# Cross-attention values as three products of high and low parts in five of eight head groups

### What does this kernel compute?

```python
def _gqa(q, k, v):
    scale = 1.0 / np.sqrt(q.shape[-1])
    scores = jnp.einsum('bsghd,btgd->bghst', q, k) * scale
    p = jax.nn.softmax(scores, axis=-1)
    return jnp.einsum('bghst,btgd->bsghd', p, v)
...
kvx = jnp.einsum('bsi,oi->bso', cond, w_kv_x)
kx, vx = jnp.split(kvx, 2, axis=-1)
kx = _ln(kx.reshape(b, sc, g, d), kxln_w, kxln_b)
vx = vx.reshape(b, sc, g, d)
xout = _gqa(qx, kx, vx).reshape(b, s, nh * d)
```

### What does the change do?

In groups 2 to 6, ScalarE still copies the projected values and the turned probabilities out of PSUM, now rounded to fp32r as the high part; VectorE then subtracts that part from what is in PSUM, and this gives the low part and releases the banks in ScalarE's place (`values_low`, `probs_low`). `cross_values` calls `three` on the parts. Groups 0, 1 and 7 keep the fp32 product. The squares `kx_sq` have one buffer in place of two, and several buffers share space with others.

```diff
     with ExitStack() as ctx:
         sb = lambda name, shape, dt=F32: ctx.enter_context(nc.sbuf_tensor(name, shape, dt))
         pair = lambda name, shape: tuple(sb(f"{name}_{n}", shape, F32R) for n in ("hi", "lo"))
+        def two_types(name, shape):
+
+            with nc.sbuf_tensor(name + "_f32", shape, F32) as full:
+                pass
+            return full, sb(name, shape, F32R)
+
         w = wb["w"]
         xq_own, xq_all = sb("xq_own", [P, 2, KD, P], F32R), sb("xq_all", [P, 2, KD, T], F32R)
-        v0_raw, v0 = sb("v0_raw", [P, KD, P]), pair("v0", [P, KD, P])
         wp_raw, wp = sb("wp_raw", [P, 4, D]), pair("wp", [P, 4, D])
         qk_raw, qk_self, q_full, q = sb("qk_raw", [P, 2, 6, P]), sb("qk_self", [P, 4 * P]), sb("q_full", [P, 2 * P]), pair("q", [P, 2 * P])
         vs = sb("v_self", [P, 2, TT, P])
-        kx_raw, kx_sq = sb("kx_raw", [P, CT, P]), [sb(f"kx_sq{i}", [P, UNIT, P]) for i in range(2)]
+        kx_raw, kx_sq = sb("kx_raw", [P, CT, P]), sb("kx_sq", [P, UNIT, P])
         kx = pair("kx", [P, CPAD])
-        vx = [sb(f"vx{i}", [P, CT, P]) for i in range(2)]
+        vx_full, vx_hi = zip(*(two_types(f"vx{i}", [P, CT, P]) for i in range(2)))
+        vx = [(vx_hi[i], sb(f"vx{i}_lo", [P, CT, P], F32R)) for i in range(2)]
         probs_s, probs_x = sb("probs_self", [P, HPG, T]), sb("probs_cross", [P, HPG, CTX])
-        sT, pT = sb("sT", [P, TT, 2 * P]), [sb(f"pT{i}", [P, UNIT, 2 * P]) for i in range(2)]
+        sT = sb("sT", [P, TT, 2 * P])
+        pT_full, pT_hi = zip(*(two_types(f"pT{i}", [P, UNIT, 2 * P]) for i in range(2)))
+        spare_full, spare = two_types("pT1_lo", [P, UNIT, 2 * P])
+        pT = [(pT_hi[0], sb("pT0_lo", [P, UNIT, 2 * P], F32R)), (pT_hi[1], spare)]
         diag, rsum_rows = sb("rsum_diag", [P, 2 * HPG, P], F32R), sb("rsum_rows", [P, HPG * P])
         smx_parts, ones_r = sb("smx_parts", [P, 2 * HPG], F32R), sb("ones_r", [P, P], F32R)
         ys, es, yx, ex = (sb(n, [P, 2 * P], BF16) for n in ("y_self", "e_self", "y_cross", "e_cross"))
-        wide_s, wide_x = sb("wide_self", [P, 2 * P]), sb("wide_cross", [P, 2 * P])
+        wide_s, wide_x = x_res[:, 0], x_res[:, 1]
+        v0_raw, *v0 = (flat(z)[:, i * 2 * P:(i + 1) * 2 * P].rearrange("p (k d) -> p k d", k=KD) for i, z in enumerate((spare_full, spare, spare)))
+
+        in_parts = lambda g: 2 <= g < GROUPS - 1
         cat_s, cat_x = [sb(f"cat_self{i}", [P, 2 * P], F32R) for i in range(2)], sb("cat_cross", [P, 2 * P], F32R)
         ident, neg_half, to_integer, from_integer = (const[n] for n in ("ident", "neg_half", "to_integer", "from_integer"))
         ln, inv_smooth, pscale = sb("ln_params", [P, 8]), sb("inv_smooth", [P, GROUPS, 4]), sb("pscale", [P, 2])
...
                 n, r = unit_rows(m)
                 t0, ps = UNIT * m, x_view(f, m, *unit_rows(m))
 
-                if UNITS * f + m >= 2:
-                    act.wait_ge(s["x_summed"], UNITS * f + m - 1)
-                act.activation(kx_sq[m % 2][0:r, 0:n], ps[:, :, 0:P], ACT.Square).then_inc(s["x_squared"], 1)
+                if UNITS * f + m >= 1:
+                    act.wait_ge(s["x_summed"], UNITS * f + m)
+                act.activation(kx_sq[0:r, 0:n], ps[:, :, 0:P], ACT.Square).then_inc(s["x_squared"], 1)
+                if in_parts(f):
+                    act.activation(vx[f % 2][0][0:r, t0:t0 + n], ps[:, :, P:], ACT.Copy)
+                    act.activation(kx_raw[0:r, t0:t0 + n], ps[:, :, 0:P], ACT.Copy).then_inc(s["x_copied"], 1)
+                    return
                 act.activation(kx_raw[0:r, t0:t0 + n], ps[:, :, 0:P], ACT.Copy).then_inc(s["x_copied"], 1)
-                sl.release(act.activation(vx[f % 2][0:r, t0:t0 + n], ps[:, :, P:], ACT.Copy), "X", f, m)
+                sl.release(act.activation(vx_full[f % 2][0:r, t0:t0 + n], ps[:, :, P:], ACT.Copy), "X", f, m)
 
             def inputs_rounded():
 
...
 
                 n, r = unit_rows(m)
                 sl.wait_full(act, "T", g, m)
-                sl.release(act.activation(pT[m % 2][0:r, 0:n].rearrange("p t n -> p (t n)"), flat(at("T", g, m))[0:r, 0:n * 2 * P], ACT.Copy), "T", g, m)
+                out = (pT_hi if in_parts(g) else pT_full)[m % 2][0:r, 0:n].rearrange("p t n -> p (t n)")
+                if in_parts(g):
+                    act.activation(out, flat(at("T", g, m))[0:r, 0:n * 2 * P], ACT.Copy).then_inc(s["pT_hi"], 1)
+                else:
+                    sl.release(act.activation(out, flat(at("T", g, m))[0:r, 0:n * 2 * P], ACT.Copy), "T", g, m)
 
             def output_weights(g):
 
...
                 n, r = unit_rows(m)
                 t0 = UNIT * m
                 dve.wait_ge(s["x_squared"], UNITS * f + m + 1)
-                dve.tensor_reduce(ssq[0:r, t0:t0 + n], kx_sq[m % 2][0:r, 0:n], AX.X, ALU.add).then_inc(s["x_summed"], 1)
+                dve.tensor_reduce(ssq[0:r, t0:t0 + n], kx_sq[0:r, 0:n], AX.X, ALU.add).then_inc(s["x_summed"], 1)
                 if m % 2:
                     x_variance(f, m // 2)
+
+            def values_low(f, m):
+                n, r = unit_rows(m)
+                t0 = UNIT * m
+                dve.wait_ge(s["x_copied"], UNITS * f + m + 1)
+                sl.release(dve.tensor_tensor(vx[f % 2][1][0:r, t0:t0 + n], x_view(f, m, n, r)[:, :, P:], vx[f % 2][0][0:r, t0:t0 + n].bitcast(F32), ALU.subtract), "X", f, m)
+
+            def probs_low(g, m):
+                n, r = unit_rows(m)
+                dve.wait_ge(s["pT_hi"], UNITS * (g - 2) + (1, 2, 4, 3)[m])
+                hi, lo = (z[0:r, 0:n].rearrange("p t n -> p (t n)") for z in pT[m % 2])
+                sl.release(dve.tensor_tensor(lo, flat(at("T", g, m))[0:r, 0:n * 2 * P], hi.bitcast(F32), ALU.subtract), "T", g, m)
 
             def x_normed(f, i):
                 dve.wait_ge(s["x_copied"], UNITS * f + 2 * i + 2)
...
             x_stats(1, 3)
             for g in range(GROUPS):
                 f, more, project = g + 1, g + 1 < GROUPS, 0 < g < GROUPS - 1
+                if in_parts(g - 1):
+                    probs_low(g - 1, 3)
+                    probs_low(g - 1, 2)
                 if g:
                     self_max(g)
                 row_max(g, 0, 0)
...
                     output_added(g - 1)
                 if project:
                     x_stats(f, 0)
+                    if in_parts(f):
+                        values_low(f, 0)
                 if f + 1 < GROUPS:
                     centre_group(dve, wb, f + 1)
+                if in_parts(g):
+                    probs_low(g, 0)
                 if project:
                     x_stats(f, 1)
+                    if in_parts(f):
+                        values_low(f, 1)
                 if g == FF_SUMMED:
                     ternary_scale()
                 if project:
                     x_normed(f, 0)
+                if in_parts(g):
+                    probs_low(g, 1)
+                if project:
                     x_stats(f, 2)
+                    if in_parts(f):
+                        values_low(f, 2)
                     x_stats(f, 3)
+                    if in_parts(f):
+                        values_low(f, 3)
                 if project:
                     x_split(f, 0)
                     x_normed(f, 1)
...
                     pe.wait_ge(s["rows_copied"], g + 1)
                 for i, t in enumerate(unit_tiles(m)):
                     r = rows_of(t)
-                    last = pe.matmul(at("OX", g)[:, 0, 0:2 * P], vx[g % 2][0:r, t], pT[m % 2][0:r, i], start=t == 0, stop=t == CT - 1)
+                    out, values, probs = at("OX", g)[:, 0, 0:2 * P], tuple(z[0:r, t] for z in vx[g % 2]), tuple(z[0:r, i] for z in pT[m % 2])
+                    if in_parts(g):
+                        last = three(pe, out, values, probs, t == 0, t == CT - 1)
+                    else:
+                        last = pe.matmul(out, vx_full[g % 2][0:r, t], pT_full[m % 2][0:r, i], start=t == 0, stop=t == CT - 1)
                 if m == UNITS - 1:
                     sl.filled(last, "OX", g)
 
```

More of the change, by code:

```diff
@@ L797, in attention_two @@
                  "rounded_s rounded_x rounded_v part_ready own_ready hT_ready y_ready rounded ff_in ff_abs ff_inv ff_wide "
-                 "ff_done had_in had_copied first_qk v0_step")
+                 "ff_done had_in first_qk v0_step pT_hi")
         s = {n: sem("b_" + n) for n in names.split()}
@@ L875, in _ @@
         def _(sp):
-            sp.dma_start(v0_raw[:], dram["w_first_value"]).then_inc(s["consts_in"], 16)
+            sp.dma_start(v0_raw, dram["w_first_value"]).then_inc(s["consts_in"], 16)
             sp.dma_start(own[:], dram["own_tile"]).then_inc(s["own_in"], 16)
@@ L928, in first_value_weights @@
                 pool.wait_ge(s["v0_step"], 1)
-                pool.tensor_copy(flat(v0[0]), flat(v0_raw)).then_inc(s["v0_step"], 1)
+                pool.tensor_copy(v0[0], v0_raw).then_inc(s["v0_step"], 1)
                 pool.wait_ge(s["v0_step"], 2)
```

(10 more changed lines are left out.)

### What does the profiler show before the change?

One profiled execution on the slowest core, in us unless ns is written; L12 is line 12 of the kernel. 1 busy time (PEld: TensorE's weight loads), 2 busy tenths in 40 slices (PEclk: granted clock), 3 DMA queues, 4 the chain that ended last, 5 costly groups with the idle time before them and its releaser, 6 DMA issues. The chain is left out here.

```text
span 408.9 us, 6924 instructions; the slowest of 8 cores (407.2 to 408.9 us)
## 1 busy us (share of the span) xinstructions
PE 370.2 (91%) x2594; PEld 344.7 (84%) x2594; DVE 273.6 (67%) x603; ACT 250.6 (61%) x449; POOL 225.8 (55%) x214
## 2 busy tenths in 40 slices
PE   1998899999787788899999999999999999988794
PEld 1988788898687677799999999999999999978773
DVE  2175776879667788848668669669669566553554
ACT  3436346373323754887797797787978988574032
POOL 2434848667514376566666666666576566632130
PEclk9999999999899899999999999999999999998998
DMA  7840271611002204004205107001321310010000
GB/s 211 253 156 0 95 283 41 209 50 53 0 2 77 95 0 192 15 2 142 117 1 204 56 0 238 22 0 54 134 79 47 128 38 16 2 51 2 0 2 13
DMA packets 7520, 31.47 MB, mean 77 GB/s; under 512 B 2112, under 2 KB 2368, under 8 KB 5184
## 3 DMA queue, kind: packets, MB, share of 16 engines
q1 hardware_dynamic: 7488, 31.04, 22.2%
HBM read 30.90 MB, written 0.13 MB: 76 GB/s over the span
## 5 line engine op out<-in xcount | busy, mean ns | idle before, releaser
L139 PE MATMUL b_slot<-wb_hi,ctx_features_hi 128*128 128x256 f32 (+1 forms) x208 | 62.1, 298 | 2.1 <-ACT v_self L1041 1.1
L140 PE MATMUL b_slot<-wb_lo,ctx_features_hi 128*128 128x256 f32 (+1 forms) x208 | 58.6, 282 | 0.0
L141 PE MATMUL b_slot<-wb_hi,ctx_features_lo 128*128 128x256 f32 (+1 forms) x208 | 58.2, 280 | 0.0
L1600 PE MATMUL b_slot<-pT,vx 128*128 128x256 f32 (+1 forms) x208 | 50.4, 381 | 0.2 <-ACT pT L1101 0.2
L744 POOL TENSOR_TENSOR wb_lo<-wb_raw,wb_hi 128x512 fp32r<-128x512 f32 (+1 forms) x16 | 39.4, 2464 | 17.2 <-DVE q_lo L1282 7.6
L1600 PEld LDWEIGHTS b_slot<-pT,vx 128*128 128x128 f32 (+1 forms) x208 | 38.5, 192 | 4.3 <-ACT pT L1101 0.5
L1294 DVE TENSOR_REDUCE mxp<-b_slot 128x1 f32<-128x800 f32 (+1 forms) x32 | 31.0, 987 | 15.9 <-PE b_slot L141 15.8
L139 PEld LDWEIGHTS b_slot<-wb_hi,ctx_features_hi 128*128 128x128 f32 (+1 forms) x208 | 38.5, 185 | 2.8 <-ACT v_self L1041 1.2
L1086 ACT ACTIVATE probs_cross<-b_slot,mxx 128x800 f32<-128x800 f32 (+1 forms) x32 | 29.4, 925 | 17.5 <-DVE mxx L1298 17.1
L140 PEld LDWEIGHTS b_slot<-wb_lo,ctx_features_hi 128*128 128x128 f32 (+1 forms) x208 | 38.3, 184 | 0.6
L141 PEld LDWEIGHTS b_slot<-wb_hi,ctx_features_lo 128*128 128x128 f32 (+1 forms) x208 | 38.5, 185 | 0.0
(11 more groups left out here) (325 smaller groups left out, 1152.7 us busy)
## 6 DMA issues: line engine op xcount, KB each, us to landing
wb_raw<-dram_w_group SPq DMA_DIRECT2D x8, 1024.0 KB, 9.4
vg_raw<-dram_abc_vg SPq DMA_DIRECT2D x4, 1024.0 KB, 7.6
wp_raw<-dram_w_proj SPq DMA_DIRECT2D x8, 512.0 KB, 4.5
sqk_raw<-dram_abc_sqk SPq DMA_DIRECT2D x3, 768.0 KB, 5.8
wo_raw<-dram_abc_wo SPq DMA_DIRECT2D x4, 512.0 KB, 4.8
ff_raw<-dram_w_gate SPq DMA_DIRECT2D x2, 1024.0 KB, 6.9
ff_raw<-dram_w_up SPq DMA_DIRECT2D x2, 1024.0 KB, 7.1
ff_raw<-dram_w_down SPq DMA_DIRECT2D x2, 1024.0 KB, 6.8
```

The lines of the kernel that those rows point to most:

```text
L139: pe.matmul(out, lh, rh, start=first, stop=False, **kw)
L140: pe.matmul(out, lh, rl, start=False, stop=False, **kw)
L141: return pe.matmul(out, ll, rh, start=False, stop=last, **kw)
L1600: last = pe.matmul(at("OX", g)[:, 0, 0:2 * P], vx[g % 2][0:r, t], pT[m % 2][0:r, i], start=t == 0, stop=t == CT - 1)
```

### How long did it take before?

| | before |
|---|---|
| median of 3 runs | 411.18 us (411.01 to 411.76) |
| the profiled execution's own time | 410.69 us |
| its span, slowest core (core 6) | 408.9 us |
| TensorE busy | 370.2 us (91%) |
| TensorE weight loads busy | 344.7 us (84%) |
| VectorE busy | 273.6 us (67%) |
| ScalarE busy | 250.6 us (61%) |
| GpSimd busy | 225.8 us (55%) |
| mean granted TensorE clock, all cores | 0.982 to 0.985 |

### What happened to the run time?

The kernel now needs 3.7% more time.

The changed kernel takes 426.36 us (median of 4 runs, 426.09 to 427.7) where the kernel before takes 411.37 us (411.01 to 411.76). The ratio is 1.0368, with a 95% interval of 1.0347 to 1.0389: 15 us slower, and above the range of the prediction.

What follows compares the result with a forecast made beforehand. TensorE set the pace before; with VectorE's 28 us of work and about 3 us of waits, a group takes some 31.3 us. Four groups losing about 1.6 us each give 411.2 + 6.4 = 417.6; predicted 417.5 us, range 411 to 424.

Steps and rivals of the forecast that it cites:

- the lone buffer: ScalarE has one buffer of squares where it had two; listed among what TensorE feels through PSUM, with no size of its own.
- TensorE's saving, 4.6 to 5 us: Cross values: three products of parts take 0.36 us against 0.43 us, saving 0.07 us a tile, 13 tiles in five groups.
- VectorE's side of a group: In each group, subtractions add about 5.8 us to 22 us; VectorE works 28 us, plus about 3 us of waits.
- three waits: VectorE's waits for GpSimd's root, the turned keys and their second half: 1.55, 1.27 and 0.90 us before, about 3 us left.
- A loss of 1.6 us in a full group: Each of the four groups with both additions, values and probabilities, loses about 1.6 us, a group taking some 31.3 us.
- The ends of the stretch: The group before the four, with values only, loses a little; the last, with probabilities only, gains about as much back.
- The banks: A PSUM bank pair is given back only after VectorE's queued subtraction, the first probabilities behind the centring of weights; TensorE feels it.

### Why was the prediction wrong?

The sign was right, and so was the place of the main loss, VectorE's list. The size was not: 417.5 us was forecast, with a range up to 424, and 426.36 us came, against 411.37 us before. The loss of 15 us has two causes, each shown by a run of its own. Lengths of turns of the loop are read on VectorE; the five turns named below all have subtractions of the probabilities, four of them also of the values.

- **The main cause: low parts on VectorE, about 10.2 us.** With two buffers of squares given back, the changed kernel still took 421.86 us, 1.0249 times the kernel before. The five turns took 157.7 us there, 147.5 us before. With the subtractions left out they took 145.8 us, with subtractions of one column, which release the banks at the same places, 150.0 us. So the three products bring 1.7 us, the release of banks in VectorE's turn costs 4.3 us, and the time of the subtractions costs 7.6 us. The buffers that share space did so in all these kernels, so they are not the cause.
- **The second cause: one buffer of squares, 4.7 us.** This edit alone, made in the kernel before, made it 1.0114 times as long (1.0092 to 1.0137). The loss falls once, ahead of the first group: ScalarE's fourth square waited 4.8 us until VectorE, whose list had the statistics of the first queries in between, had summed the third. TensorE began its next projections 3.0 us later for it, and ran them in part at a lower granted clock (0.50 to 0.68 over 5 us, where it was 0.91 to 1.00). The prediction named the lone buffer among the things that TensorE would feel, but gave it no term, and looked for it in the groups, where it costs next to nothing (147.49 us for five turns with and without it; 0.2 us in the changed kernel). This is the largest step that failed, 4.7 of the 8.9 us that were missing: an edit made beside the change was not followed through the part of the program ahead of the loop.

Point by point:

- *TensorE's saving, 4.6 to 5 us: mis-sized in effect.* A product of parts does follow after 0.12 us, so three cost 0.35 us where an fp32 product took 0.43 us. The Trainium skill, "FP8 and Floating Point Precision", section "TensorE Precision Notes", says that true fp32 takes four passes through the array; the trace about agrees, 0.43 / 0.12 is 3.6. But only 1.7 us of the saving reached the time with the subtractions left out: a turn took 29.15 us on average where it had taken 29.5 us, not the 28.5 us that the whole saving would leave. TensorE then waited about 0.2 us a turn for normed keys from VectorE and 0.2 us for the self probabilities from GpSimd, where its timeline shows no wait before the change. So other engines' paths were nearly as long as TensorE's work: TensorE busy throughout was taken for TensorE alone being the bound.
- *VectorE's side of a group, 28 us of work and 3 us of waits: two errors that partly cancelled.* The forecast put 5.8 us of subtractions on top of 22 us of work, and counted three waits as left, 3 us in all. The subtractions were as long as counted, 1.22 us at 1,024 and 0.69 us at 512 columns. But VectorE's busy time in a turn rose by 4.7 us, from 21.50 to 26.22 us, as others of its operations took less in the new order (a multiplication in the centring of the weights 0.42 us in place of 1.59). Its idle time was 5.7 us, not 3: the three waits came to 0.95, 0.99 and 0.89 us, but two waits for the scores (0.83 and 1.27 us) had no term, and short gaps make the rest. So it is partly luck that the sum, 31.3 us, came near the 31.9 us that were measured.
- *A loss of 1.6 us in a full group: too small.* A group took 31.9 us against a mean of 29.5 us in the same turns before: 2.4 us lost. (The forecast's own lengths, 31.3 and 29.77 us, differ by 1.5 us, and four such groups lose 6.1 us where 6.4 was added.) TensorE fell behind with VectorE: its self scores, which stand ahead of the scores that VectorE waited for, waited 0.62 us themselves for the bank of the last probabilities.
- *The ends of the stretch: taken to cancel, they cost 0.6 us.* The turn with low parts of the values alone was to lose a little and lost nothing (29.59 us, before 29.60). The one with those of the probabilities alone was to win about as much back and lost 0.6 us (30.28 us, before 29.66).
- *The banks: a part only.* TensorE did wait for the bank of the first probabilities, as forecast, about 1.1 us a group. With this bank released ahead of the centring of the weights that wait was gone, and the kernel was 2.2 us slower still: TensorE waited for normed keys instead (0.62 us, and 1.55 us where it was 0.65), as two operations of VectorE took 1.1 us longer in that order. Taking away the wait that showed did not win its time; what the release is worth with those operations unchanged is not shown.

What stays open: the 4.3 us put down to the release hold eight short operations a group as well. The split between release and length rests on the turns of one profiled execution of each kernel, though its eight cores agree within 0.3 us; by the times of the whole kernels (421.86, 413.52 and 410.85 us) the length is worth 8.3 us and the release 2.7. With the banks freed early by ScalarE and the low parts made from SBUF the kernel took 438.0 us, but some subtractions became twice as long there, so that it does not tell the two apart. How the 4.7 us of the lone buffer divide between the wait and the lower clock behind it is read from a trace; no run separates them.

### What carries over to other kernels?

When the engine that sets the pace has work moved to a second engine, compare not busy shares but the way round the loop: here VectorE was idle for 8.1 us of a 29.6 us turn, yet of 4.7 us more work only half went into that idle time, and the other half, 2.4 us, lengthened the turn. What was left, 5.7 us, was mostly waits for other engines. Price each side edit of a change as well, a buffer given up for room above all, and follow it through the whole program: the dearest place can lie ahead of the loop. And where an engine is seen waiting for a bank, move the release once before calling it the cause; the wait may only move on.

### What did the runs show of the hardware?

Some VectorE operations that began while GpSimd was working lasted until GpSimd's operation had ended. With the low parts made from two operands in SBUF, a subtraction of 1,024 columns took 2.49 us, from 299.89 us, under a GpSimd operation that ran from 299.63 to 301.30 us: the rest of that and 1.1 us more. In the same kernel it took 1.22 us, from 306.52 us, while GpSimd did nothing. From PSUM it took 1.22 us under a GpSimd operation too (from 292.01 us, with GpSimd at work from 291.75 to 293.42 us). The Trainium skill, "SBUF — State Buffer", section "SBUF: two separate sides", tells of an SBUF port pair that VectorE and GpSimd share under an exclusive lock, held for the whole instruction, among others by VectorE operations with two inputs in SBUF against a GpSimd operation that reads SBUF; the traces of these subtractions agree with it.

In the run that released a bank early, a two-element scaling began at 293.35 us, after the start of a GpSimd operation that ran from 293.28 to 294.75 us, and ended at 294.78 us; the same operation took 0.94 us when it began nearer to the end of GpSimd's. It has one tensor as input, and no run here shows what held it. So in this kernel a reordering on VectorE changes not only what waits but how long its operations last.
